# Moving loads of the first quad behind a barrier and to other queues in an attention and feed-forward layer

## The chip, the cores and the metric

The kernel runs on one core of a Trainium2 chip. The time is device microseconds of one execution. It was taken in three runs of the kernel before; a further execution was taken with the hardware profiler, and all rows of the trace are from that one. The engines are PE (TensorE, matmuls; PEld is its weight loads), DVE (VectorE), ACT (ScalarE), POOL (GpSimd) and SP (SyncE, which here only issues DMAs). SPq, ACTq and so on are the engines' instruction queues.

## The reference

A layer with four sequences of 1024 tokens of 256 channels, in float32: attention with 16 heads of 16 channels and binarized weights, then a gated feed-forward network with ternary weights, each with a layer norm ahead and behind it and a residual.

```
x = x + _layernorm(_L0_attn_ref(_layernorm(x, axis=-1), ...), axis=-1)
x = x + _layernorm(_L0_ffn_ref(_layernorm(x, axis=-1), ...), axis=-1)

# attention: Wb = mean|W| per row * sign(W); q, k, v = x @ Wb.T + b, split into heads
att = jax.nn.softmax(jnp.einsum('bhtd,bhsd->bhts', q, k) * scale, axis=-1)
y = jnp.einsum('bhts,bhsd->bhtd', att, v);   return y @ binarize(Wp).T + bp

# feed-forward: h = silu(x @ w1.T * s1) * (x @ w2.T * s2); h = gelu(h @ h1.T * t1)
# h = gelu(h @ h2.T * t2); return h @ w3.T * s3
```

## The kernel before

The program has three blocks of instructions: `project`, `attention` and `tail_ffn`. A barrier stands at the end of each: every engine runs its own list of the block, drains, and waits until all have. The engines run their lists in order; they wait for each other by semaphores, and a DMA adds 16 to its semaphore when it has landed.

`project` is the head. It takes the first sequence in two blocks of 512 tokens (u = 0, 1), normalises it, turns it and makes queries, keys and values. Queries and keys are split into a high and a low part (HI, LO) of fewer bits each: ACT copies the high part (`high_of_qk`), DVE subtracts it for the low part (`low_of_qk`). They are stored to `qk_scr` in DRAM and read back in another shape, as rows of 16 channels by tokens, into the tiles `q_st[0]` and `k_st[0]` of the first quad (a quad is four heads). `load_rows(eng, z, part, u)` does that for queries (z = 0) or keys (z = 1), one part and one token block: four DMAs of 64 KB for HI, two for LO, each issued by `load_row` (L199). SP issues all of them but the keys of u = 1, which ACT issues. Values are scaled by DVE, get their bias on POOL (`bias_v`) and go from `v_aug` to `v_st[0]` by `load_first_v`, on SP's queue. The head also computes a bound on the scores: squares, column sums on PE, maxima on DVE, a square root on ACT (L671), spread by PE (L748), written as `shift` by DVE (L560), and put into one row of `q_st[0]` by two DMAs (L477), which are the last that SP issues in the block. ACT ends the block with a dummy exponential (`warm`), whose table it loads ahead of it.

`attention` runs in turns, 64 for each sequence, eight for each quad and half of the queries. In turn t PE makes the scores of 128 keys against 512 queries for four heads (`scores`, L1153), ACT takes the exponential (L1308), and PE multiplies these by the values two turns later (`pv`, L1167). After eight turns DVE copies the sums `y_ps` out (`copy_y`, L1333) and PE may start the next eight. Between the turns, at places written out by hand, the projections of the next sequence are made: PE's transposes and projections, DVE's splitting (`split_qk`, L1372 to L1388), SP's stores of the parts (`store_part`, L963). In `split_qk` the tile of a part is used again two columns later, so DVE waits there for the store. In some turns DVE checks the bits of a chunk of feed-forward weights (`check_w`, L1340 and L1343) that SP has copied within DRAM (`to_scratch`) and loaded (`load_w`, which waits for that copy in L940).

SP's list behind the barrier, in order: the load of the next block's x (`load_xb`, L957), two stores of values (L1040), the store of `shift` (L1042), four stores of the second half of query and key parts (L1045), then the loads of quad 1 (`load_quad`), the first weight chunk, and from there what each turn asks for. PE waits ahead of its first score for `loaded[0]`, 16 for each of 24 row loads, and for `m_loaded[0]`, the shift rows:

```
if s == 0 and tb == 0:
    pe.wait_ge(loaded[u], loads_of(g))
    pe.wait_ge(m_loaded[u], m_loads_of(g))
```

and ahead of the first value matmuls for both loads of values, by one semaphore. In turns 0 to 7 the scores read queries of the first 512 tokens, in turns 8 to 15 of the second; in turns 4 to 7 and 12 to 15 they read keys and values of the second 512 tokens.

Of the kernel before, what the change touches and what calls it, by code (L numbers as in the profile page):

```python
# [10 lines left out]
ACT = mybir.ActivationFunctionType  # L11
# [4 lines left out]
BATCH, SEQ, DIM = 4, 1024, 256  # L16
# [128 lines left out]
class First:  # L145
# [4 lines left out]
    v_loaded: object  # L150

# [69 lines left out]
FIRST_EXTRA = STACK_LOADS - 1  # L221
# [6 lines left out]
def loads_of(g):  # L228
    return 16 * (QUAD_LOADS * (g // 2 + 1) + (FIRST_EXTRA if g % 2 == 0 else 0))


def layer(nc, x, attn_w, attn_wT, attn_b, attn_b_rows, ffn_w, ffn_s, ffn_s3, out):
# [14 lines left out]
    with ExitStack() as keep, ExitStack() as until_ffn:  # L247
# [32 lines left out]
        with ExitStack() as until_w:  # L280
            first = First(
                part=[[until_w.enter_context(nc.sbuf_tensor(f"part{s}{u}", [P, QK, BLK], F32R)) for u in range(BATCH_BLOCKS)]
                      for s in range(2)],
                v_aug=[until_w.enter_context(nc.sbuf_tensor(f"v_aug{u}", [P, HEADS // QUAD, TILES, QUAD, VCOLS], F32))
                       for u in range(BATCH_BLOCKS)],
                v_stored=keep.enter_context(nc.semaphore("first_v_stored")),
                v_loaded=keep.enter_context(nc.semaphore("first_v_loaded")),
            )
            spent = project(nc, x, attn_w, attn_wT, attn_b, attn_b_rows, ffn_s, ffn_s3, c, qk_scr, v_scr, m_scr, quads, first)
# [23 lines left out]
def project(nc, x, attn_w, attn_wT, attn_b, attn_b_rows, ffn_s, ffn_s3, const, qk_scr, v_scr, m_scr, quads,  # L313
# [7 lines left out]
    with ExitStack() as ctx:  # L321
# [95 lines left out]
        def load_rows(eng, z, part_of, u):  # L417

            st = (quads.q, quads.k)[z][0]
            for n, i in enumerate(i for i in range(PARTS) if PART[z][i] == part_of):  # L420
                for hh in range(2):
                    load_row(eng, qk_scr, st, z, i, (hh + n + z) % 2, 0, quads.loaded[0], slice(u * BLK, (u + 1) * BLK))
# [5 lines left out]
        def _(sp):  # L428
# [3 lines left out]

            def load_first_v(u):
                sp.wait_ge(aug_done, u + 1)
                sp.dma_start(quads.v[0][:, TILES * u:TILES * (u + 1), :],
                             v_aug[u][:, 0, :, :, :].rearrange("p t j n -> p t (j n)")).then_inc(first.v_loaded, 16)
# [22 lines left out]
            load_rows(sp, 0, HI, 0)  # L459
            sp.wait_ge(high_by_act, 1)  # L460
            store(HI, 1, 0, hi_stored)
            load_rows(sp, 1, HI, 0)
# [3 lines left out]
            load_rows(sp, 0, LO, 0)  # L466
            load_rows(sp, 1, LO, 0)
            load_first_v(0)
            sp.wait_ge(hi_stored, 16 * BATCH_BLOCKS)
            load_rows(sp, 0, HI, 1)  # L470
            sp.wait_ge(lo_stored, 16)
            load_rows(sp, 0, LO, 1)
            load_first_v(1)
# [93 lines left out]
        def _(pool):  # L567
# [14 lines left out]

            pool.memset(ident[:, :], 0.0).then_inc(filled, 1)
# [29 lines left out]
            for u in range(BATCH_BLOCKS):  # L613
                bias_v(u)

        @block.scalar
        def _(act):
# [47 lines left out]
            high_of_qk(0, 1)  # L665
            act.wait_ge(rows_set, ROWS_SET)
            act.wait_ge(rows_by_pool, ROWS_SET)
            act.wait_ge(hi_stored, 16 * BATCH_BLOCKS)
            load_rows(act, 1, HI, 1)
            act.wait_ge(top_done, 3)  # L670
            act.activation(bound[:, :], product[:, :], ACT.Sqrt).then_inc(root_done, 1)  # L671
            act.wait_ge(lo_stored, 16)
            load_rows(act, 1, LO, 1)
            high_of_qk(1, 1)
            act.activation(warm[:, :], eps[:, :], ACT.Exp)
# [77 lines left out]
def attention(nc, const, qk_scr, v_scr, m_scr, y_scr, ffn_w, w_scr, sum_scr, W, quads, first, x, tail_in, inv_scr, spent):  # L753
# [12 lines left out]
    with ExitStack() as ctx:  # L766
# [141 lines left out]
        def _(sp):  # L908
# [7 lines left out]
            def most_of_rows(b):  # L916

                g = b * QUADS_OF_BATCH
                if b == 0:
                    sp.wait_ge(stored, 16 * REST_STORES)  # L920
                    sp.wait_ge(first.v_stored, 16 * (BATCH_BLOCKS + 1))
                sp.wait_ge(loaded[0], loads_of(g))
# [114 lines left out]

            load_xb(0)
# [79 lines left out]
        def _(pe):  # L1118
# [20 lines left out]
            def scores(turn):  # L1139
# [4 lines left out]
                if s == 0 and tb == 0:  # L1144
                    pe.wait_ge(loaded[u], loads_of(g))
                    pe.wait_ge(m_loaded[u], m_loads_of(g))
                for pp in range(PAIRS):
# [9 lines left out]
            def pv(turn):  # L1157
# [4 lines left out]
                if turn == 0:  # L1162
                    pe.wait_ge(first.v_loaded, 16 * BATCH_BLOCKS)
# [1217 lines left out]
```

## Time and profile before

| | us |
|---|---|
| three runs: median (lowest to highest) | 1169.46 (1166.7 to 1173.56) |
| the profiled execution | 1167.74 |
| its span in the trace | 1166.0 |
| PE busy | 1130.3 (97%) |
| ACT busy | 922.5 (79%) |
| DVE busy | 749.4 (64%) |
| POOL busy | 97.0 (8%) |
| first score matmul | 39.25 |
| last exponential of attention | 538.3 |

The span runs from the first to the last instruction of the trace. A timeline row gives start, duration, engine, line and operation; in brackets stands how long the engine was idle ahead of it and what ended that. A merged row (x4) runs from the start of the first to the end of the last. A DMA on an engine's queue (SPq, ACTq) shows how long its issue took, not its landing. The granted clock (PEclk) is TensorE's, as a share of 2.4 GHz. The DMA share is the busy time of the 16 DMA engines.

### The profile page before, as it was taken

Reading aid. Unit: us, or ns where it says so; the run is one execution under the profiler, and the core shown is the slowest. Engines: PE = TensorE matmul, PEld = TensorE weight load, DVE = VectorE, ACT = ScalarE, POOL = GpSimd, SP = SyncE. Lnnn points to the kernel's source line nnn. Section 1 sums busy time; section 2 is a strip of 40 time slices with the busy share of each in tenths; the row PEclk is TensorE's granted clock in tenths of the full one; section 3 lists DMA queues with packets and bytes.
Section 4 is the critical chain, followed back from the end, with each engine's and each line's share of the span. In section 5 each row is a group of like instructions: output and inputs, shape, how many; then the busy total and the mean of one; then the engine's idle time right before and its main releaser. Section 6 shows DMA issues by size and latency. Waiting matters only on the chain.

```text
span 1166.0 us, 21113 instructions
## 1 busy us (share of the span) xinstructions
PE 1130.3 (97%) x8241; PEld 769.6 (66%) x8241; DVE 749.4 (64%) x1162; ACT 922.5 (79%) x1218; POOL 97.0 (8%) x140
## 2 busy tenths in 40 slices
PE   6699999999999999998999999999999999999997
PEld 4233333333333322324999999999999999999997
DVE  8354524363345436795876878768778687687666
ACT  6689999999999999996676676667756766677665
POOL 6001000101010100010010000010100000101000
PEclk9799999999999999999999999999999999999999
DMA  5989768996879859954332430433324314333031
GB/s 187 242 213 236 189 101 188 219 224 105 166 166 198 178 97 224 266 159 174 109 110 76 145 128 22 153 137 109 113 71 145 128 32 168 113 109 131 15 127 56
DMA packets 67319, 167.03 MB, mean 143 GB/s; under 512 B 10390, under 2 KB 27414, under 8 KB 61062
## 3 DMA queue, kind: packets, MB, share of 16 engines
q1 hardware_dynamic: 66924, 165.18, 52.9%
q8 instruction: 70, 1.15, 0.4%
q10 hardware_dynamic: 288, 0.39, 0.2%
q14 instruction: 37, 0.30, 0.1%
HBM read 122.21 MB, written 52.43 MB: 150 GB/s over the span
## 4 chain that ended last, share of the span: by engine, by line
PE 52%; DVE 1%; issue 0%; ACT 0%; ACTq 0%
PE ffn_ps L1893 36%; PE ffn_ps L1831 5%; PE ffn_ps L1832 5%; PE ffn_ps L1906 5%; PE side_ps L1798 1%; PE side_ps L1806 1%; DVE ln_stats L2242 0%; DVE o_sb L2253 0%; DVE o_sb L2250 0%; DVE o_sb L2240 0%; ACT op_hi L2008 0%; DVE ln_mean_var L2244 0%; DVE ln_rstd L2248 0%; DVE op_lo L2148 0%; ACTq L2001 0%
## 5 line engine op out<-in xcount | busy, mean ns | idle before, releaser
L1308 ACT ACTIVATE probs<-s_ps 128x1024 f32<-128x1024 f32 x512 | 475.3, 1140 | 29.0 <-PE s_ps L1153 28.2
L1167 PE MATMUL y_ps<-probs,v_st 128*17 128x512 f32 x2048 | 270.3, 600 | 4.3 <-ACT probs L1308 2.1
L1893 PE MATMUL ffn_ps<-op_hi,W 128*128 128x256 f32 x1024 | 240.4, 279 | 0.0
L1893 PE MATMUL ffn_ps<-op_lo,W 128*128 128x256 f32 x1024 | 240.4, 279 | 0.0
L1153 PEld LDWEIGHTS s_ps<-q_st,k_st 50*128 50x128 f32 x1024 | 88.1, 185 | 208.9 <-ACT probs L1308 171.9
L2148 DVE TENSOR_TENSOR op_lo<-feed,op_hi 128x1024 fp32r<-128x1024 f32 x144 | 175.3, 1222 | 67.7 <-ACT op_hi L2008 67.6
L1153 PE MATMUL s_ps<-q_st,k_st 50*128 50x512 f32 x1024 | 207.1, 469 | 8.4 <-DMA q_st<-shift 7.9
L1893 PEld LDWEIGHTS ffn_ps<-op_lo,W 128*128 128x128 f32 x1024 | 192.6, 188 | 0.3
L1893 PEld LDWEIGHTS ffn_ps<-op_hi,W 128*128 128x128 f32 x1024 | 192.4, 188 | 0.3
L2008 ACT ACTIVATE op_hi<-feed 128x1024 fp32r<-128x1024 f32 x144 | 151.2, 1055 | 50.0 <-DVE feed L2166 21.9
L1893 PE MATMUL ffn_ps<-op_lo,sums_of_w 128*128 128x256 f32 x768 | 180.7, 279 | 0.0
L1893 PE MATMUL ffn_ps<-op_hi,sums_of_w 128*128 128x256 f32 x768 | 180.6, 279 | 0.0
L1893 PEld LDWEIGHTS ffn_ps<-op_lo,sums_of_w 128*128 128x128 f32 x768 | 144.5, 188 | 0.0
L1893 PEld LDWEIGHTS ffn_ps<-op_hi,sums_of_w 128*128 128x128 f32 x768 | 144.3, 188 | 0.0
L2037 ACT ACTIVATE feed<-feed,scales 128x256 f32<-128x256 f32 x192 | 86.9, 501 | 29.8 <-DVE feed L2191 15.1
L1831 PE MATMUL ffn_ps<-x_hi,W 128*128 128x512 f32 x256 | 99.8, 390 | 2.8 <-issue 2.8
L1832 PE MATMUL ffn_ps<-x_lo,W 128*128 128x512 f32 x256 | 99.7, 389 | 0.0
L1975 ACT ACTIVATE gate<-ffn_ps,scales 128x512 f32<-128x512 f32 x64 | 43.9, 688 | 64.3 <-PE ffn_ps L1832 64.3
L1167 PEld LDWEIGHTS y_ps<-probs,v_st 128*17 128x17 f32 x2048 | 34.5, 95 | 82.0 <-issue 72.6
L1333 DVE COPY y_sb<-y_ps 128x512 f32<-128x512 f32 x32 | 22.1, 690 | 103.1 <-PE y_ps L1167 103.1
L2141 DVE SCALAR_TENSOR_TENSOR feed<-ffn_ps,scales,gate 128x512 f32<-128x512 f32 x64 | 47.0, 747 | 32.3 <-PE ffn_ps L1832 32.3
L1906 PE MATMUL ffn_ps<-W,op_hi 128*128 128x256 f32 x256 | 62.0, 284 | 0.6 <-DVE op_lo L2148 0.6
(207 smaller groups left out, 1310.0 us busy)
## 6 DMA issues: line engine op xcount, KB each, us to landing
sums_of_w<-sum_scr SPq DMA_DIRECT2D x48, 1024.0 KB, 5.1
k_st<-qk_scr SPq DMA_DIRECT2D x90, 128.0 KB, 6.6
q_st<-qk_scr SPq DMA_DIRECT2D x90, 128.0 KB, 7.1
w_scr<-ffn_w SPq DMA_DIRECT2D x16, 704.0 KB, 7.8
W<-w_scr SPq DMA_DIRECT2D x16, 704.0 KB, 5.9
y_scr<-y_sb SPq DMA_DIRECT2D x32, 256.0 KB, 2.9
qk_scr<-y SPq DMA_DIRECT2D x24, 256.0 KB, 6.8
qk_scr<-sums SPq DMA_DIRECT2D x24, 256.0 KB, 7.7
```

The costliest lines, as they stand in the source:

```text
L1153: i = pe.matmul(s_ps[a % 3][:, hh, :], k_st[u][rows, pp, s * P:(s + 1) * P], q_st[u][rows, pp, tb * BLK:(tb + 1) * BLK], start=True, stop= ...
L1167: i = pe.matmul(y_ps[32 * j:32 * j + VCOLS, :], v_st[g % 2][:, s, VCOLS * j:VCOLS * (j + 1)], probs[(PAIRS * turn + j // 2) % PROBS][:, j ...
L1308: act.activation(probs[a % PROBS][:, :, :], s_ps[a % 3][:, :, :], ACT.Exp, scale=SCALE)\
L1831: pe.matmul(dst, w, x2_hi[:, c, :].bitcast(form), start=(c == 0), stop=False)
L1832: mm = pe.matmul(dst, w, x2_lo[:, c, :].bitcast(form), start=False, stop=(c == CT - 1))
L1893: mm = pe.matmul(dst[:, a * HB:(a + 1) * HB], w, part[slot][:, kt // 2, cols].bitcast(form), start=(fresh and kt == 0 and a == 0 and part ...
L1906: mm = pe.matmul(dst, part[o % RING][:, s // 2, tokens].bitcast(form), w, start=(first and part is op_hi), stop=(last and part is op_lo))
L1975: act.activation(gate[n % 2][:, :], bank[BANK_ORDER[2 * n % 6]][:, :], ACT.Silu, scale=scales[:, S1_AT + n:S1_AT + n + 1]).then_inc(gate_d ...
L2008: act.activation(op_hi[o % RING][:, :, :], operand(o), ACT.Copy).then_inc(op_hi_done, 1)
L2037: g = act.activation(dst[:, cols], src[:, cols], ACT.Gelu, scale=scales[:, at:at + 1])
L2141: dve.scalar_tensor_tensor(dst, bank[BANK_ORDER[(2 * n + 1) % 6]][:, :].rearrange("p (j t) -> p j t", j=2), scales[:, S2_AT + n:S2_AT + n ...
L2148: dve.tensor_tensor(op_lo[o % RING][:, :, :], operand(o), op_hi[o % RING][:, :, :].bitcast(F32), ALU.subtract)\
```

## The change

- The second half of the first quad's queries (u = 1, six DMAs) is no longer loaded by SP in the head. SP loads it behind the barrier, ahead of everything else there, on a semaphore of its own, `q_late`; PE waits for it in turn 8.
- The second half of the keys stays on ACT's queue, on a semaphore `k_late`; PE waits for it in turn 4.
- The two loads of values move from SP to POOL, each behind the addition that it needs, on two semaphores; PE waits for the second in the value matmuls of turn 4.
- ACT's order at the end of the head: the last copy comes first, then two of the four HI loads, the square root, the two others, the dummy exponential with its table load, and the two LO loads last.
- The count for the first score goes from 24 row loads to 12.

```diff
-FIRST_EXTRA = STACK_LOADS - 1
+LATE_LOADS = 2 * PARTS
+FIRST_LESS = QUAD_LOADS - 2 * LATE_LOADS
...
-    return 16 * (QUAD_LOADS * (g // 2 + 1) + (FIRST_EXTRA if g % 2 == 0 else 0))
+    return 16 * (QUAD_LOADS * (g // 2 + 1) - (FIRST_LESS if g % 2 == 0 else 0))
...
-        def load_rows(eng, z, part_of, u):
+        def load_rows(eng, z, part_of, u, done, copies=(0, 1)):
             st = (quads.q, quads.k)[z][0]
             for n, i in enumerate(i for i in range(PARTS) if PART[z][i] == part_of):
                 for hh in range(2):
-                    load_row(eng, qk_scr, st, z, i, (hh + n + z) % 2, 0, quads.loaded[0], slice(u * BLK, (u + 1) * BLK))
+                    if n in copies:
+                        load_row(eng, qk_scr, st, z, i, (hh + n + z) % 2, 0, done, slice(u * BLK, (u + 1) * BLK))
...
             sp.wait_ge(lo_first_stored, 16)
-            load_rows(sp, 0, LO, 0)
-            load_rows(sp, 1, LO, 0)
-            load_first_v(0)
-            sp.wait_ge(hi_stored, 16 * BATCH_BLOCKS)
-            load_rows(sp, 0, HI, 1)
-            sp.wait_ge(lo_stored, 16)
-            load_rows(sp, 0, LO, 1)
-            load_first_v(1)
+            load_rows(sp, 0, LO, 0, quads.loaded[0])
+            load_rows(sp, 1, LO, 0, quads.loaded[0])
             sp.wait_ge(shift_done, 1)
...
+            def load_first_v(u):
+                pool.wait_ge(aug_done, u + 1)
+                pool.dma_start(quads.v[0][:, TILES * u:TILES * (u + 1), :],
+                               v_aug[u][:, 0, :, :, :].rearrange("p t j n -> p t (j n)")).then_inc(first.v_loaded[u], 16)
...
             for u in range(BATCH_BLOCKS):
                 bias_v(u)
+                load_first_v(u)
...
             high_of_qk(0, 1)
+            high_of_qk(1, 1)
             act.wait_ge(rows_set, ROWS_SET)
             act.wait_ge(rows_by_pool, ROWS_SET)
             act.wait_ge(hi_stored, 16 * BATCH_BLOCKS)
-            load_rows(act, 1, HI, 1)
+            load_rows(act, 1, HI, 1, first.k_late, copies=(0,))
             act.wait_ge(top_done, 3)
             act.activation(bound[:, :], product[:, :], ACT.Sqrt).then_inc(root_done, 1)
+            load_rows(act, 1, HI, 1, first.k_late, copies=(1,))
+            act.activation(warm[:, :], eps[:, :], ACT.Exp)
             act.wait_ge(lo_stored, 16)
-            load_rows(act, 1, LO, 1)
-            high_of_qk(1, 1)
-            act.activation(warm[:, :], eps[:, :], ACT.Exp)
+            load_rows(act, 1, LO, 1, first.k_late)
...
+            for i in range(PARTS):
+                for hh in range(2):
+                    load_row(sp, qk_scr, q_st[0], 0, i, hh, 0, first.q_late, slice(BLK, SEQ))
             load_xb(0)
...
+                if turn == TILES:
+                    pe.wait_ge(first.k_late, 16 * LATE_LOADS)
+                if turn == ST:
+                    pe.wait_ge(first.q_late, 16 * LATE_LOADS)
...
-                if turn == 0:
-                    pe.wait_ge(first.v_loaded, 16 * BATCH_BLOCKS)
+                if turn in (0, TILES):
+                    pe.wait_ge(first.v_loaded[turn // TILES], 16)
```

## Rows read from the trace of the kernel before

**Rows 1.** Busy time by stretch: each engine (instructions), then PEclk, DMA share, GB/s.

```profile
38.00:40.00 2.00, 0.75 (x4) 0.71 (x6) 0.00 (x0) 0.00 (x0) 0.36 (x5) 0.50 0.50 119
40.00:73.00 33.00, 32.50 (x200) 10.45 (x196) 12.68 (x28) 30.08 (x32) 1.23 (x2) 0.89 1.04 285
46.00:48.00 2.00, 2.00 (x14) 0.32 (x14) 0.15 (x1) 1.55 (x2) 0.00 (x0) 0.71 1.08 414
100.00:200.00 100.00, 99.94 (x685) 32.82 (x687) 45.60 (x84) 95.26 (x103) 4.19 (x4) 1.00 0.78 181
```

**Rows 2.** SP's queue at the barrier: a tile row (ns min/median/max), then timeline.

```profile
L435 SPq DMA_DIRECT2D v_st<-v_aug x2: 476/504/533, 30.8 to 34.3; - x2
...
31.37 2.92 SPq L199 DMA_DIRECT2D q_st<-qk_scr  x6
34.86 1.44 SPq L477 DMA_DIRECT2D q_st<-shift  x2
37.08 0.39 SPq L957 DMA_DIRECT2D zn<-x  x1
```

**Rows 3.** Drains at the end of `project`, by source line: ns, start in us.

```profile
L321 POOLq DRAIN  x1: 3051/3051/3051, 27.4 to 27.4; - x1
...
L321 ACTq DRAIN  x1: 2512/2512/2512, 32.8 to 32.8; - x1
L321 DVEq DRAIN  x1: 1258/1258/1258, 33.9 to 33.9; - x1
L321 SPq DRAIN  x1: 509/509/509, 36.4 to 36.4; - x1
```

**Rows 4.** ACT's timeline at the end of the head.

```profile
26.56 1.04 ACT L636 ACTIVATE part<-qk 128x1024 fp32r<-128x1024 f32 x1
28.91 1.96 ACTq L199 DMA_DIRECT2D k_st<-qk_scr  x4
30.92 0.20 ACT L671 ACTIVATE bound<-product 1x1 f32<-1x1 f32 x1 [3.32 <-issue]
```

**Rows 5.** DVE's and POOL's timeline in the head.

```profile
24.26 1.93 DVE L508 TENSOR_TENSOR part<-qk,part 128x1024 fp32r<-128x1024 f32 x1 [0.67 <-ACT part L636]
...
29.29 0.20 DVE L555 TENSOR_SCALAR product<-top_qk 1x1 f32<-1x1 f32 x1
...
31.42 0.75 DVE L560 TENSOR_SCALAR shift<-zeros,xT_ps 16x1024 fp32r<-16x1024 f32 x1 [1.75 <-PE xT_ps L748]
32.09 1.20 DVE L508 TENSOR_TENSOR part<-qk,part 128x1024 fp32r<-128x1024 f32 x1
...
25.07 5.29 POOL L580 TENSOR_TENSOR v_aug<-v_aug,bias_row 128x1024 f32<-128x1024 f32 x2
```

**Rows 6.** PE at the barrier: timeline, then the branch ahead of the scores by source line.

```profile
39.25 1.65 PE L1153 MATMUL s_ps<-q_st,k_st 50*128 50x512 f32 x6 [7.87 <-DMA q_st<-shift]
...
L1286 PEldq COMPARE_BRANCH  x4: 327/330/378, 38.0 to 417.3; - x4
```

**Rows 7.** SP behind the barrier: its waits from 0 to 90 us, then timeline.

```profile
SPq L940 <- DMA w_scr<-ffn_w: 4.0, 1, 4.0
...
65.50 1.28 SPq L963 DMA_DIRECT2D qk_scr<-y  x1
```

**Rows 8.** DVE and PE around turn 18, timeline.

```profile
73.58 0.43 DVE L1377 CAST y<-pj_qk 128x512 fp32r<-128x512 f32 x1 [0.18 <-DMA qk_scr<-sums]
...
78.42 0.68 DVE L1333 COPY y_sb<-y_ps 128x512 f32<-128x512 f32 x1
...
79.25 1.05 PE L1167 MATMUL y_ps<-probs,v_st 128*17 128x512 f32 x8 [1.61 <-DVE y_sb L1333]
```

**Rows 9.** PE's first value matmuls, timeline; a stretch between attention and the rest.

```profile
43.72 1.91 PE L1167 MATMUL y_ps<-probs,v_st 128*17 128x512 f32 x8
...
541.00:542.00 1.00, 0.00 (x0) 0.00 (x0) 0.49 (x1) 0.00 (x0) 0.00 (x0) 1.00 0.00 0
```

**Rows 10.** PE's transposes in turn 4, timeline.

```profile
49.53 0.66 PE L1181 MATMUL p_ps<-ident,zn 128*128 128x128 f32 x4
```

More of the change, by code:

```diff
@@ L150 @@
     v_loaded: object
+    q_late: object
+    k_late: object
 def x_by_block(x):
@@ L286, in layer @@
                 v_stored=keep.enter_context(nc.semaphore("first_v_stored")),
-                v_loaded=keep.enter_context(nc.semaphore("first_v_loaded")),
+                v_loaded=[keep.enter_context(nc.semaphore(f"first_v_loaded{u}")) for u in range(BATCH_BLOCKS)],
+                q_late=keep.enter_context(nc.semaphore("first_q_late")),
+                k_late=keep.enter_context(nc.semaphore("first_k_late")),
             )
@@ L431, in store @@
                              part[s][u][:, 2 * c:2 * c + 2, :].bitcast(F32)).then_inc(done, 16)
[L433 to L436, printed above, removed]
             for u in range(BATCH_BLOCKS):
@@ L458, in _ @@
             sp.wait_ge(hi_stored, 16)
-            load_rows(sp, 0, HI, 0)
+            load_rows(sp, 0, HI, 0, quads.loaded[0])
             sp.wait_ge(high_by_act, 1)
             store(HI, 1, 0, hi_stored)
-            load_rows(sp, 1, HI, 0)
+            load_rows(sp, 1, HI, 0, quads.loaded[0])
             sp.wait_ge(low_done, 2)
@@ L921, in most_of_rows @@
                     sp.wait_ge(first.v_stored, 16 * (BATCH_BLOCKS + 1))
+                    sp.wait_ge(first.q_late, 16 * LATE_LOADS)
+                    sp.wait_ge(first.k_late, 16 * LATE_LOADS)
                 sp.wait_ge(loaded[0], loads_of(g))
```

## Prediction

> **What bounds the kernel now.** I read the page first (PE busy for 97% of the span), then PE and DMA by stretches. From 100 to 200 us PE is busy for 99.94 of 100 us at a granted clock of 1.00 [rows 1]; such a stage gets shorter only if it starts earlier. So the question is what the head is worth, and whether an earlier start is still there when that stage begins. The timeline by engine shows the head. PE stands idle for 7.87 us ahead of the first score at 39.25 us, and the last thing it waits for is the DMA of the shift row [rows 6]. SP issues that DMA at 34.86 us, behind two loads of values and six row loads of late queries [rows 2]. The drains of the engines at the end of the first block show who reaches the barrier last: SP at 36.4 + 0.51 = 36.9 us, ahead of it ACT at 35.35, DVE at 35.12 and POOL at 30.43 [rows 3]. SP's first issue behind the barrier stands at 37.08. So the head ends with SP's queue, and the change empties that queue.
>
> I then read the 40 us behind the first score for waits of PE that were not there because of SP. The DMA engines are full: a share of 1.04 from 40 to 73 us, with a hole just ahead of it, 0.50 at 38 to 40 us [rows 1]. In that time SP stands 4.0 us at the copy of the first weight chunk (L940) and then issues the first store of query parts at 65.50 [rows 7]. DVE needs that store's landing for its cast at 73.58, does two weight checks behind it and copies y at 78.42; PE waits 1.61 us for that copy, until 79.25 [rows 8]. **This is the second place where the time is set**: a chain through full DMA engines, SP and DVE that PE meets in turn 18.
>
> **The change part by part.**
>
> ScalarE. The last copy (1.06 us) moves up into ACT's pause: the copy before ends at 26.56 + 1.04 = 27.60, the row loads start at 28.91 [rows 4]. 1.31 us of cover, so nothing, with 0.25 us to spare; without cover the row loads would be late by what is missing. The square root waits behind four issues of 1.96 us together and starts at 30.92, though its input, DVE's product, ends at 29.49 [rows 4, 5]. Behind two issues it starts at 28.91 + 0.98 = 29.9: **-1.0 us**. The table load and the dummy exponential then run while the last two loads wait for their store; these are issued at 31.9 as before, so ACT drains at about 32.8 instead of 35.35.
>
> DVE. The shift (0.75 us) starts at 30.4 instead of 31.42 and the two subtractions follow without the pause between them, 1.20 us and about as much: 31.15 + 2.4 = 33.55. But the same subtraction took 1.93 us at 24.26, while POOL was at work [rows 5], and POOL now works longer. So DVE drains between 33.55 and 35.0 (both subtractions at 1.93). I take 33.6, since POOL's second addition should end at about 31.5.
>
> SP. Removed ahead of the shift are two loads of values (0.50 each) and six query loads (2.92 together) [rows 2]. The load before them ends by 30.8 [rows 2], the shift is ready at 31.15, so the shift's DMAs are issued at 31.2 instead of 34.86 and SP drains at 36.9 - 3.7 = 33.2.
>
> GpSimd. Two issues are added between and behind its additions; POOL issues no DMA in this trace. From below, the same transfers on SP's queue take 0.50 [rows 2]. From above I take 1.28, the dearest issue among the rows [rows 7]. POOL's two additions end at 30.36 [rows 5] and it drains at 30.43, so with the issues it drains between 31.4 and 33.0. I take 31.4, because the same transfer is the nearest row; then DVE is last. Below nothing it can't be: the issues stand between POOL's own instructions. The Trainium skill (DMA: Bandwidth & Descriptors, "Latency and other measured facts") puts the first byte of a GpSimd DMA at about 1 us; as an estimate that is a drain at 32.4, which changes nothing. No run here shows it.
>
> So the barrier opens at about 33.7 instead of 37.0: **-3.3 us**, bounds -1.9 (both subtractions slow) and -3.6 (SP alone). PE's branch behind the barrier ends at 38.4, 1.4 us behind it [rows 6]; that is the floor for the first score, 35.1. The shift landed 4.4 us behind its issue, with a longer queue ahead of it; at the same delay it lands at 35.6. First score at 35.6 instead of 39.25: a **lead of 3.6 us**, bounds 1.9 and 4.1.
>
> Late loads and new waits. PE waits for the late keys in turn 4 and for the late queries in turn 8, and all its later work and ACT's exponentials are queued behind these. The transposes of turn 4 stood at 49.53 before, 10.3 us behind the first score [rows 10], so at about 46 now. The keys are issued as early as before (by 32.7) and queries by 33.7 + 2.9 = 36.6, with 4.4 us to landing, like the shift. Both waits cost nothing, with 5 us of cover and more; if the landings took 5 us longer, the late keys would be the first to cost. SP now has 2.9 us of query loads ahead of everything behind the barrier: the load of the next block's x, the stores of values and shift, four stores of parts, the loads of quad 1, the weight chunks. The x load is issued at 36.6 instead of 37.08, only 0.5 earlier. PE's transposes ask for it 3.6 us earlier, so whatever cover they had shrinks by 3.1 us, and PE may wait there. A loss up to the lead itself is made up in turn 18, where PE has to wait anyway (below).
>
> Where the lead goes. All transfers are still made, and the DMA engines were full from 40 to 73 us [rows 1]. The stores that DVE waits for can land earlier only by the idle time that the change fills: the hole at 38 to 40 us, 2.0 x 0.5 = 1.0 us at most, 0.5 if it merely moves with the x load. I take 0.8. So DVE casts at 72.8, copies y at 77.6, and PE goes on at 79.25 - 0.8 = 78.45. PE comes there 3.6 us earlier and waits 1.61 + 3.6 - 0.8 = 4.4 us. **The sum is -0.8 us, not -3.6**; what is late next is the landing of the part stores. Bounds: +0.5 (barrier barely earlier, so the x load later and a larger hole) and -1.0. Behind turn 18 the stage is bound by PE, so the 0.8 stays.
>
> On the profiled execution, 1167.74 (span 1166.0), that is 1166.9. It lies 1.7 below the median of the three runs; on the median, 1169.46, it is **1168.7**.
>
> **The rivals.**
>
> Clock. PE now waits 4.4 us in turn 18. Before the first score it had stood idle 7.87 us, and the granted clock was 0.50 at 38 to 40, the lower level of 1.2 GHz; between attention and the rest PE does nothing from 541 to 542 us and the clock stays 1.00, which is 2.4 GHz [rows 1, 6, 9]. 4.4 us lies between these, so either can come. If it falls, each turn at half clock costs at least the difference in the value matmuls, 1.91 at 43.72 against 1.05 at 79.25 [rows 8, 9], 0.86 us. The clock came back within 46 to 48 us (0.71 there), some 3.5 us after the value matmuls began at 43.72, so two turns: +1.7. Then -0.8 + 1.7 = +0.9, 1170.4.
>
> Lead kept. If the copy of the weight chunk ends earlier by as much as SP starts earlier (row loads that run faster apart from each other), turn 18 brings no new wait: -3.6, 1165.9. For it: SP's 4.0 us at L940 are a wait for landing alone. Against it: the share of 1.04.
>
> GpSimd last: slower than before, and the change not doing what it says. If its two issues take over 36.9 - 30.4 = 6.5 us together, 3.2 each, POOL's drain opens the barrier no earlier than before. Then the query loads stand in front of x, the DMA engines run dry before they arrive, and all behind them is 0.5 to 2.9 us later: about +1.6, 1171.1. For it: none of its prices is in the trace, and POOL and DVE disturbed each other at 24.26 [rows 5]. Against it: 3.2 us is six times the same transfer on SP's queue. The Trainium skill (SBUF — State Buffer, "SBUF: two separate sides") has a rule that speaks for it: GpSimd cannot write a DMA's descriptors while VectorE holds the port that they share. By that rule the second issue would wait for DVE's last subtraction, 33.55, and POOL would drain at about 34.1: the barrier 0.5 later, still ahead of 37.0, so the sum would be -0.5. The trace cannot show it.
>
> **How the numbers follow.** Forecast 0.43 (1168.7), clock 0.27 (1170.4), lead kept 0.15 (1165.9), GpSimd last 0.15 (1171.1). These lie within 5.2 us. The three runs of before spread from 1166.7 to 1173.56, so a median of a few has some 1.5 us of its own to either side: 1164.4 to 1172.6. 0.5% is 5.8 us, about what a measurement of this kernel can tell from no change; only the lead kept with a low draw (0.06) or GpSimd far dearer than its bound (0.05) leaves it: faster 0.06, same 0.89, slower 0.05.
>
> **What the profile of the changed kernel would show.** SP's shift DMA at 31.2 and its first query load behind the barrier at 33.7; DVE with the last drain; the first score at 35.6; no wait of PE on late keys or queries; DMA share near 1 at 38 to 40; the y copy at about 77.6, and ahead of the value matmuls of turn 18 an idle time of 4 to 5 us on PE in place of 1.61. A granted clock under 1.00 behind that wait is the clock rival; no longer wait there is the lead kept; POOL's drain behind DVE's by microseconds is the third. The prediction is wrong if the first part store, at 65.50 before, is issued over 2 us earlier, or if the barrier doesn't open before 35.

## The result, and the profile after

The changed kernel is slower by some 0.4%: a median of 1175.58 us in 8 runs against 1168.89 us of the kernel before, a ratio of 1.0044 with a 95% interval of 1.0026 to 1.0062. The forecast was 1168.7, the range ended at 1172.6. The profiled execution of the changed kernel took 1179.15 us (span 1177.4), the longest of the 8, so its span shows 11.4 us more than before, of which some 4.8 come from two later places that the last fence of this section deals with.

How the first block ends shows in the drains of the engines at the barrier, here of the changed kernel by source line (duration in ns, start in us):

```profile
L326 DVEq DRAIN  x1: 3985/3985/3985, 31.0 to 31.0; - x1
L326 POOLq DRAIN  x1: 4022/4022/4022, 32.4 to 32.4; - x1
L326 ACTq DRAIN  x1: 150/150/150, 32.9 to 32.9; - x1
L326 SPq DRAIN  x1: 495/495/495, 34.2 to 34.2; - x1
```

GpSimd's timeline there (start, duration), and behind it the summary of its two value loads by their tile (us from issue to landing):

```profile
29.14 0.75 POOL L580 DMA_DIRECT2D v_st<-v_aug  x1 [0.31 <-POOL v_aug L575]
29.91 2.18 POOL L575 TENSOR_TENSOR v_aug<-v_aug,bias_row 128x1024 f32<-128x1024 f32 x1
32.40 0.56 POOL L580 DMA_DIRECT2D v_st<-v_aug  x1 [0.31 <-POOL v_aug L575]
```

```profile
DMA to landing us min/median/max: 3.9/4.2/4.6
```

The drains of ACT, SP and DVE end at 33.06, 34.65 and 34.97 (PE drained before them, at 30.96). GpSimd's issues are cheap (0.75 and 0.56), the second is over at 32.96; but its drain, begun at 32.37, lasts until 32.37 + 4.02 = 36.39. The second load, issued at 32.40, lands 3.9 us later, at 36.3. **GpSimd's drain ended when its DMA had landed**, and it is the last of the five. SP's first issue behind the barrier is the first line of the next fence (SP's timeline): 36.63, where [rows 2] had 37.08.

```profile
36.63 3.83 SPq L201 DMA_DIRECT2D q_st<-qk_scr  x6
40.51 0.43 SPq L961 DMA_DIRECT2D zn<-x  x1
...
56.86 0.63 SPq L940 DMA_DIRECT2D w_scr<-ffn_w  x1
...
69.61 0.59 SPq L967 DMA_DIRECT2D qk_scr<-y  x1
```

The six query loads now stand behind a barrier that came only 0.45 us earlier, so the x load comes 3.4 us later than before. Stretches of 2 us of the changed kernel, with the DMA share as the last column but one:

```profile
34.00:36.00 2.00, 0.00 (x0) 0.00 (x0) 0.91 (x1) 0.00 (x0) 0.00 (x0) 0.50 0.73 131
36.00:38.00 2.00, 0.00 (x0) 0.00 (x0) 0.48 (x1) 0.00 (x0) 0.00 (x0) 0.50 0.12 31
38.00:40.00 2.00, 1.65 (x6) 0.89 (x6) 0.00 (x0) 1.04 (x2) 0.36 (x5) 0.50 0.50 139
40.00:42.00 2.00, 1.72 (x6) 0.71 (x6) 0.00 (x0) 2.00 (x3) 0.00 (x0) 0.50 0.27 53
42.00:44.00 2.00, 2.00 (x10) 0.30 (x10) 0.00 (x0) 2.00 (x3) 0.00 (x0) 0.50 0.57 160
44.00:46.00 2.00, 2.00 (x12) 0.66 (x12) 0.89 (x3) 1.24 (x2) 0.00 (x0) 0.50 1.09 384
```

Where before there was one hole of 2 us [rows 1], the share now lies at 0.12 to 0.57 for 8 us, from 36 to 44. All behind that is late: the copy of the weight chunk by 2.85 us (54.01 before), the first part store by 4.1 [rows 7]. The chain ends in turn 18, where DVE's cast waits for the landing of the part stores (`sums` is the second of a pair); the timelines of DVE (cast and y copy) and PE in the changed kernel:

```profile
77.54 0.43 DVE L1388 CAST y<-pj_qk 128x512 fp32r<-128x512 f32 x1 [3.80 <-DMA qk_scr<-sums]
...
82.37 0.68 DVE L1344 COPY y_sb<-y_ps 128x512 f32<-128x512 f32 x1
...
83.19 1.91 PE L1178 MATMUL y_ps<-probs,v_st 128*17 128x512 f32 x8 [5.23 <-DVE y_sb L1344]
85.03 1.22 PE L1164 MATMUL s_ps<-q_st,k_st 50*128 50x512 f32 x4
```

The cast, the y copy and the value matmuls stand 3.95 us later than in [rows 8]. Up to there PE had lost 0.33 us: its scores of turn 18 start at 77.23, before at 76.90. (The first score was 1.12 us earlier, at 38.13, but the clock came back 1 us later, in the stretch from 48 to 50 instead of 46 to 48, and the transposes of turn 4 waited 0.33 us for x.) It then waits 5.23 us instead of 1.61, and its value matmuls take 1.91 instead of 1.05. The stretches of the changed kernel show why, and show the two later places:

```profile
80.00:82.00 2.00, 0.00 (x0) 0.00 (x0) 1.90 (x4) 0.00 (x0) 0.00 (x0) 1.00 0.48 178
82.00:84.00 2.00, 0.81 (x4) 0.18 (x8) 1.97 (x4) 0.00 (x0) 0.00 (x0) 0.62 0.05 18
86.00:88.00 2.00, 2.00 (x10) 0.15 (x8) 0.00 (x0) 1.87 (x2) 0.00 (x0) 0.50 1.01 115
90.00:92.00 2.00, 2.00 (x17) 1.31 (x13) 0.57 (x1) 0.93 (x2) 0.00 (x0) 1.00 1.10 123
...
522.00:526.00 4.00, 4.00 (x22) 1.00 (x15) 3.56 (x7) 1.94 (x2) 0.00 (x0) 0.60 0.20 70
553.00:557.00 4.00, 3.65 (x9) 2.89 (x10) 0.00 (x0) 1.18 (x2) 0.00 (x0) 0.57 0.89 315
```

The first of the two later stretches in the kernel before:

```profile
522.00:526.00 4.00, 4.00 (x32) 1.27 (x28) 3.60 (x8) 4.00 (x6) 0.00 (x0) 1.00 0.22 84
```

The granted clock fell to 0.50 (1.2 GHz) from 82 to 89 us. So the loss adds up: 0.33 us at turn 18's scores, 3.6 of longer wait, and 2.7 of slower turns behind it; the first exponential of turn 48 starts at 145.29, before at 138.65: **+6.6 us**. That is close to the 6.7 between the medians; the ratio of 1.0044 is 5.1 us. (The whole head of this execution starts 0.58 us later than that of the kernel before, ahead of all that was edited, so of the 6.6 some 6.1 are the change's.) The falls at 522 and 553 add 3.2 and 1.6 to this one execution. They aren't the change's: the kernel before with one part alone (e2 below), whose turn 18 is as before, shows falls in the same two places of its work, at 516 and 546, and e4 shows neither.

### The profile page after: what moved, and what is told of

It reads as the page before. It is cut to its first block, busy times and chain, and to the rows that moved or that the text cites. A ratio compares the mean times of both kernels' runs of the same rounds, so it can differ in the third digit from the quotient of the medians.

```text
span 1177.4 us, 21116 instructions
## 1 busy us (share of the span) xinstructions
PE 1137.8 (97%) x8241; PEld 772.2 (66%) x8241; DVE 750.3 (64%) x1162; ACT 923.0 (78%) x1218; POOL 98.4 (8%) x142
## 4 chain that ended last, share of the span: by engine, by line
PE 52%; DVE 1%; issue 0%; ACT 0%; ACTq 0%
PE ffn_ps L1904 36%; PE ffn_ps L1842 5%; PE ffn_ps L1843 5%; PE ffn_ps L1917 5%; PE side_ps L1809 1%; PE side_ps L1817 1%; DVE ln_stats L2253 0%; DVE o_sb L2264 0%; DVE o_sb L2261 0%; DVE o_sb L2251 0%; ACT op_hi L2019 0%; DVE ln_mean_var L2255 0%; DVE ln_rstd L2259 0%; DVE op_lo L2159 0%; ACTq L2012 0%
## 5 line engine op out<-in xcount | busy, mean ns | idle before, releaser
L1178 PE MATMUL y_ps<-probs,v_st 128*17 128x512 f32 x2048 | 273.6, 607 | 9.5 <-DVE y_sb L1344 7.3
L2152 DVE SCALAR_TENSOR_TENSOR feed<-ffn_ps,scales,gate 128x512 f32<-128x512 f32 x64 | 47.2, 747 | 35.5 <-PE ffn_ps L1843 35.5
```

The lines of the kernel that those rows point to most:

```text
L1178: i = pe.matmul(y_ps[32 * j:32 * j + VCOLS, :], v_st[g % 2][:, s, VCOLS * j:VCOLS * (j + 1)], probs[(PAIRS * turn + j // 2) % PROBS][:, j ...
L2152: dve.scalar_tensor_tensor(dst, bank[BANK_ORDER[(2 * n + 1) % 6]][:, :].rearrange("p (j t) -> p j t", j=2), scales[:, S2_AT + n:S2_AT + n ...
```

## The experiments

The theory after this first look: GpSimd's drain waits for its DMA and holds the barrier (A); behind it the six query loads stand ahead of everything that SP has to do (A2); turn 18 takes the loss, through the part store; the clock adds to it (C). The kernels below are compared with the kernel before, run beside them. The head starts up to 1.1 us later in one execution than in another, ahead of all that was edited (DVE's product at 29.29 before, at 29.29 to 30.36 in the others), so the table counts from that product. Its columns: SP's first issue behind the barrier, the y copy of turn 18 and the first exponential of turn 48, each less the product's start; PE's wait ahead of turn 18's value matmuls (us, as all before it); the ratio to the kernel before.

| kernel | barrier | y copy | PE wait | turn 48 | ratio [95%] |
|---|---|---|---|---|---|
| before | 7.79 | 49.13 | 1.61 | 109.36 | 1 |
| changed | 6.76 | 52.50 | 5.23 | 115.42 | 1.0044 [1.0026, 1.0062] |
| e1 values on SP | 4.99 | 50.45 | 5.43 | 114.55 | 1.0022 [1.0006, 1.0039] |
| e10 values behind barrier | 4.40 | 49.95 | 5.28 | 114.08 | 1.0003 [0.9989, 1.0017] |
| e11 one value load on GpSimd | 5.31 | 51.25 | 5.74 | 114.22 | 1.0015 [0.9998, 1.0031] |
| e4 x first | 6.54 | 51.08 | 3.17 | 112.76 | 1.0022 [1.0003, 1.0041] |
| e6 weight chunk later | 7.15 | 46.68 | none | 107.71 | 0.9982 [0.9964, 0.9999] |
| e7 13 matmuls in the wait | 6.62 | 51.97 | 1.77 | 113.58 | 1.0058 [1.0038, 1.0078] |
| e12 21 matmuls in the wait | 6.91 | 52.10 | under 0.3 | 113.79 | 1.0011 [0.9996, 1.0026] |
| e2 only values on GpSimd | 7.89 | 48.87 | 1.49 | 109.12 | 1.0011 [0.9994, 1.0028] |
| e3 only late loads | 6.32 | 51.65 | 5.26 | 114.47 | 1.0035 [1.0021, 1.0049] |
| e5 only ScalarE | 7.87 | 50.74 | 1.47 | 110.98 | 0.9994 [0.9979, 1.0009] |
| e8 before, chunk later | 7.97 | 48.44 | none | 109.41 | 0.9990 [0.9976, 1.0003] |
| e9 three edits | 4.93 | 43.94 | none | 104.95 | 0.9956 [0.9941, 0.9972] |

A trace is one execution, and the ratios of kernels whose traces agree lie up to 0.5% apart (e7 and e12); steps are read from the traces, and only e9's gain stands well clear of all the others. Among the kernels with late query loads whose turn 18 wasn't edited, the ratio rises with the y copy: e10, e1, e4, e11, e3 and the changed kernel, whose y copies go from 49.95 to 52.50, have 1.0003, 1.0022, 1.0022, 1.0015, 1.0035 and 1.0044; only e11 is out of order, by less than its interval is wide.

### GpSimd's drain: e1, e10, e11

e1 puts both loads of values back on SP's queue:

```diff
             for u in range(BATCH_BLOCKS):
                 bias_v(u)
-                load_first_v(u)
...
             load_rows(sp, 1, LO, 0, quads.loaded[0])
+            load_first_v(0)
+            load_first_v(1)
             sp.wait_ge(shift_done, 1)
```

> The changed kernel with one part undone: both loads of values go back to SP's queue, ahead of the shift; GpSimd issues no DMA. Theory A (GpSimd's drain lasts until its DMA has landed, 36.4 us in the changed kernel, and that holds the barrier): POOL's drain ends by 32.2, the barrier opens at 34.5 to 35.2 (SP or VectorE last) instead of 36.5, the first query load behind it stands at 34.6 to 35.3 and the x load at 38.5 to 39.2 instead of 40.51, the y copy of turn 18 near 80 instead of 82.37. Time about 2 us under the changed kernel, 1172.5 to 1174.5, still over the kernel before, since x is still 1.5 to 2 us later than there. Theory B (the drain is only seen to end then, and something else holds the barrier): barrier still at 36.5, time 1175.5.

GpSimd's drain ended at 28.34 + 3.06 = 31.40, SP was last with 35.02, and the query loads start at 35.24, counted from the product 1.8 us earlier than in the changed kernel. The y copy follows by 2.05 us. Theory A holds, and the time stays over that of the kernel before, as expected.

e10 leaves the loads on GpSimd, but behind the barrier:

```diff
             for u in range(BATCH_BLOCKS):
                 bias_v(u)
-                load_first_v(u)
...
+            for u in range(BATCH_BLOCKS):
+                pool.dma_start(quads.v[0][:, TILES * u:TILES * (u + 1), :],
+                               first.v_aug[u][:, 0, :, :, :].rearrange("p t j n -> p t (j n)"))\
+                    .then_inc(first.v_loaded[u], 16)
             pool.sem_clear(spent)
```

> The changed kernel, but GpSimd issues the two loads of values as its first instructions behind the barrier instead of between and behind its additions ahead of it. Theory A (it is the drain that makes the DMA dear): POOL drains by 32.5, the barrier opens at 34.9 to 35.3 (VectorE or SP last), first score at 36.7 to 37.3, x issued at 38.8 to 39.2, y copy of turn 18 near 80.8; the same 1.5 to 3 us under the changed kernel as with the values on SP, 1172.5 to 1174. Rival (a DMA of GpSimd is dear or late wherever it stands): PE waits for values at its first value matmuls, or the barrier isn't earlier; 1175 or more.

The barrier was the earliest of these four kernels (changed, e1, e10, e11), the loads landed 3.2 and 4.3 us behind their issue, and PE waited for none of it. So a DMA of GpSimd isn't dear in itself; ahead of a barrier it is. The timelines of SP and DVE in e10:

```profile
54.70 0.63 SPq L934 DMA_DIRECT2D w_scr<-ffn_w  x1
...
79.79 0.68 DVE L1342 COPY y_sb<-y_ps 128x512 f32<-128x512 f32 x1
```

Here the barrier is 3.4 us earlier than in the kernel before, which is what the prediction had counted on. The weight copy is issued 24.86 us behind the product all the same, in the kernel before 24.72 (54.01 - 29.29), it takes 11.2 us to land instead of 10.5, and the y copy comes 0.8 later: the lead of the barrier is used up on SP's queue. By the ratio e10 can't be told from the kernel before; its profiled execution, 1174.83 us, is one of the three slowest of twelve.

e11 leaves one load on GpSimd, the earlier one:

```diff
             for u in range(BATCH_BLOCKS):
                 bias_v(u)
-                load_first_v(u)
+                if u == 0:
+                    load_first_v(u)
...
             load_rows(sp, 1, LO, 0, quads.loaded[0])
+            load_first_v(1)
             sp.wait_ge(shift_done, 1)
```

> The changed kernel with the second load of values back on SP, ahead of the shift; GpSimd issues the first one alone, ahead of its second addition. Theory A (the drain ends 0.1 us behind the landing of GpSimd's last DMA): that DMA lands at 33.0 to 33.8 as in the changed kernel, so POOL's drain ends at 33.2 to 33.9, no longer last; barrier at 34.9 to 35.3, time 1172.5 to 1174. Rival (the drain is long by a fixed time behind an issue, or by VectorE's work): its end stays at 36 or later, and the barrier with it.

In e11, GpSimd's drain by source line; its issue in the timeline; and the landings by tile (min: SP's load, max: GpSimd's):

```profile
L326 POOLq DRAIN  x1: 4317/4317/4317, 28.5 to 28.5; - x1
```

```profile
28.54 0.74 POOL L586 DMA_DIRECT2D v_st<-v_aug  x1 [0.30 <-POOL v_aug L581]
```

```profile
DMA to landing us min/median/max: 4.0/4.1/4.2
```

The load lands at 28.54 + 4.2 = 32.7 and the drain ends at 32.87, while GpSimd's second addition, begun at 29.31, was over at 31.50. The drain follows the landing, not the issue and not DVE, whose subtractions end at 34.3 here.

### What SP does behind the barrier: e3, e4, e2

e3 is the kernel before with the late loads alone (the diff of the change without the lines on values and on ScalarE's order).

> The kernel before with one part of the change alone: the query loads behind the barrier, ahead of the x load (and PE's waits for late queries and keys); values stay on SP, ScalarE's order is the old one. Theory A2 (what costs is SP's queue behind the barrier, 3.8 us of query loads ahead of x, stores and the copy of the weight chunk, whoever opens the barrier): barrier at 35.4 to 35.7 (ScalarE or SP last), x issued at 39.2 to 39.6, first part store near 68, y copy near 81, PE waits 4 to 5.5 us in turn 18 and the clock falls there; time 3 to 5 us over the kernel before. Theory G (the loss of the changed kernel is GpSimd's drain alone): no loss, within 1 us of the kernel before.

The timelines of SP and PE in e3:

```profile
35.61 3.45 SPq L201 DMA_DIRECT2D q_st<-qk_scr  x6
39.10 0.43 SPq L961 DMA_DIRECT2D zn<-x  x1
...
81.76 1.91 PE L1178 MATMUL y_ps<-probs,v_st 128*17 128x512 f32 x8 [5.26 <-DVE y_sb L1344]
```

GpSimd issues nothing here, the barrier is 1.5 us earlier than before, and yet x is 2.0 later, PE waits 5.26 us, and the kernel is as slow as the changed one within the intervals. Theory G falls: **the query loads at the head of SP's queue are the part that costs**, and GpSimd's drain isn't needed for the loss. What the barrier decides is how much of the cost is paid back: here it opens 1.5 us earlier than before (ScalarE and VectorE drain last, at 35.4 and 35.1), in e10 3.4 us earlier, and there the ratio shows no loss.

e4 puts the x load first:

```diff
+            load_xb(0)
             for i in range(PARTS):
                 for hh in range(2):
                     load_row(sp, qk_scr, q_st[0], 0, i, hh, 0, first.q_late, slice(BLK, SEQ))
-            load_xb(0)
```

> The changed kernel, but SP issues the load of the next block's x ahead of the six late query loads instead of behind them; all else stays, the barrier too (36.5). Theory A1 (what costs is the x load alone, 3.4 us later than before): x issued at 36.6, the y copy of turn 18 back at 78 to 78.5, no fall of the clock there, time 1168 to 1169. Theory A2 (what costs is the whole of SP's queue, with the stores and the copy of the weight chunk behind the query loads): x at 36.6, but the copy of the weight chunk is still issued near 56.5 (54.01 before) and the first part store near 69 (65.50 before), the y copy at 81 to 82.4, time 1173 to 1175.5. Theory D (six loads behind the barrier cost nothing wherever they stand): 1175.5 as well, but with the part store where it was before.

The timelines of SP and DVE in e4:

```profile
35.85 0.39 SPq L961 DMA_DIRECT2D zn<-x  x1
...
55.88 0.63 SPq L940 DMA_DIRECT2D w_scr<-ffn_w  x1
...
68.13 0.59 SPq L967 DMA_DIRECT2D qk_scr<-y  x1
...
80.39 0.68 DVE L1344 COPY y_sb<-y_ps 128x512 f32<-128x512 f32 x1
```

x is early and the first part store is still 2.6 us later than before. A1 falls: the x load alone isn't the cause. A2 had the y copy at 81 at the earliest and was a little too dark.

e2 is the kernel before with the values alone on GpSimd (the diff of the change without the other lines).

> The kernel before with one part of the change alone: the two loads of values on GpSimd's queue. Theory A (POOL's drain ends when its last DMA has landed, 0.1 us behind it as in the changed kernel): the second issue ends near 31.7, the drain at 34.5 to 35.5; SP, rid of two issues, drains at about 35.9, so both are nearly together and the barrier opens at 35.5 to 36 instead of 37.0. The x load comes about 1 us earlier, the y copy of turn 18 with it, time 0.5 to 1.5 us under the kernel before. So this part costs only beside the others, which take SP and ScalarE out of the way. Theory B (the drain was late in the changed kernel only because VectorE worked beside it): drain by 32.5, the rest the same.

The drains of e2 by source line, and the landings of its value loads:

```profile
L321 POOLq DRAIN  x1: 5161/5161/5161, 32.2 to 32.2; - x1
L321 DVEq DRAIN  x1: 1258/1258/1258, 34.7 to 34.7; - x1
L321 SPq DRAIN  x1: 510/510/510, 36.2 to 36.2; - x1
```

```profile
DMA to landing us min/median/max: 5.0/5.0/5.1
```

The drain ends at 37.38, the second load (issued at 32.24) landed 5.0 us behind its issue, at 37.2. I had given 3 us for that landing, and so a barrier at 36 at the latest, where SP's first issue stands at 37.61; it took 5.0, with the DMA share at 1.09 from 34 to 36 us (0.73 in the changed kernel), and this part gains nothing.

### Turn 18: e6, e8

Both move the wait for the first weight chunk, and its check, behind what turn 18 needs:

```diff
-                    if t in AT_W:
-                        if turn == AT_W[0]:
+                    if (t in AT_W if turn != AT_W[0] else False) or turn == FIRST_W:
+                        if turn == FIRST_W:
...
-                    if t in AT_CHECK:
+                    if (t in AT_CHECK if turn != AT_CHECK[0] else False) or turn == FIRST_CHECK:
...
+FIRST_W, FIRST_CHECK = 14, 19
```

> The changed kernel, but in the first batch SP waits for the first weight chunk and loads it in turn 14 instead of 9, and VectorE checks it in turn 19 instead of 15, so that the first part stores stand ahead of that wait and the y copy of turn 18 ahead of the check. Theory A (the loss is taken in turn 18, through the chain copy of the weight chunk, part store, cast, y copy): the first part store is issued by 64, the cast no longer waits 3.80 us for its landing, PE's 5.23 us in turn 18 go, and the clock doesn't fall at 82 to 89. Time 6 to 8 us under the changed kernel, 1167.5 to 1169.5. Rival (the loss is taken ahead of that, in PE's wait for x in turn 4 and in a late first score): the turn-18 wait goes but the time falls by at most 2 us, 1173.5 or more.

The timelines of SP and PE in e6:

```profile
63.27 0.35 SPq L968 DMA_DIRECT2D qk_scr<-y  x1
...
77.67 0.73 PE L1165 MATMUL s_ps<-q_st,k_st 50*128 50x512 f32 x4
78.33 1.05 PE L1179 MATMUL y_ps<-probs,v_st 128*17 128x512 f32 x8
```

In e6 the changed kernel keeps its late barrier and its late x, and still loses nothing: no wait, no slow turns, 0.62% faster than the changed kernel by the two ratios. So the whole loss is taken in turn 18. The edit takes two things out of that chain, the wait on SP's queue and DVE's two checks, and doesn't price them one by one: counted from the product, the cast (at 74.20) comes 3.5 us earlier than in the changed kernel and the y copy 5.8.

> The kernel before, but the first weight chunk is waited for and loaded in turn 14 instead of 9 and checked in turn 19 instead of 15. If turn 18 is the second place where the time is set: the first part store by 63.5, no wait ahead of the cast, the 1.61 us of PE ahead of the value matmuls of turn 18 go, time 1.4 to 1.8 us under the kernel before. If that wait is made up elsewhere: same as before.

In the kernel before, the 1.61 us of PE go as well, and the ratio leans that way, but by the trace no time is gained at turn 48 (109.41 against 109.36). Its first 17 turns took longer: the second exponential of turn 17 starts 1.8 us later, counted from the product. All of that is there by turn 6, and the edit begins in turn 14: the granted clock stayed low for longer in this execution, at 0.50 until 52 us, and its mean from 40 to 73 us is 0.81, where [rows 1] have 0.89. The stretch in e8:

```profile
40.00:73.00 33.00, 32.50 (x184) 10.39 (x184) 12.26 (x27) 27.57 (x30) 1.43 (x5) 0.81 0.91 242
```

From turn 18's first exponential to turn 48's e8 takes 59.4 us, the kernel before 61.2 and e6 59.5. So the wait was gained and not made up behind turn 18; in whole executions the interval leaves anything from a gain of 0.24% to a loss of 0.03%.

### The clock: e7, e12

Both give PE matmuls to do in its wait, whose results nobody reads; e12 has 21 of them, as here, e7 13.

```diff
+                if turn == 2 * ST:
+                    pe.wait_ge(probs_ready, PAIRS * (2 * ST + 2))
+                    for _ in range(21):
+                        pe.matmul(s_ps[2][:, 0, :], k_st[1][0:STACK_M, 0, 0:P], q_st[1][0:STACK_M, 0, BLK:SEQ],
+                                  start=True, stop=True)
                 if s == 0 and n:
                     pe.wait_ge(y_copied, n)
```

> The changed kernel with 13 matmuls (50 rows by 512 columns each) into a free score buffer ahead of the value matmuls of turn 18, whose results nobody reads: PE works through most of its 5.23 us wait. Theory C (the wait itself costs about 4 us, the granted clock that falls to 0.50 behind it another 2.5): the clock stays at 1.00 from 82 to 90, the exponentials of turns 18 to 21 come 1.6 us apart as in the kernel before, time 1172.5 to 1174. Rival (the clock is no part of the loss, or falls whatever PE does there): time 1175 to 1176.5. If the 13 matmuls last longer than the wait, up to 1 us is lost.

> As the run with 13 extra matmuls, with 21 of them: at 0.21 us each, as they took there, they last until the y copy is done, so PE has no idle time over 1 us in turn 18. Theory C (the clock falls because PE stands idle there, and costs 2 to 3 us of the loss): granted clock 1.00 from 78 to 92, the exponentials of turns 18 to 21 as close as in the kernel before, so 3.6 us lost there instead of 6.3; time 1172 to 1174. Rival (the clock falls all the same, or the loss stays without it): 1175 or more.

PE's timeline in e12, then its stretches:

```profile
77.95 4.94 PE L1178 MATMUL s_ps<-q_st,k_st 50*128 50x512 f32 x21
83.04 1.83 PE L1183 MATMUL y_ps<-probs,v_st 128*17 128x512 f32 x8
```

```profile
82.00:84.00 2.00, 1.85 (x12) 0.51 (x11) 1.97 (x4) 0.00 (x0) 0.00 (x0) 0.79 0.07 28
84.00:86.00 2.00, 2.00 (x14) 0.55 (x12) 1.75 (x4) 0.30 (x1) 0.00 (x0) 0.50 1.16 257
86.00:88.00 2.00, 2.00 (x18) 0.52 (x20) 0.00 (x0) 1.81 (x3) 0.00 (x0) 0.85 1.02 119
```

In e12 PE has something to do all through, and the clock falls all the same, though for about half as long; turn 48 comes 1.6 us earlier than in the changed kernel, in e7 1.8. The times don't settle it: e7 is as slow as the changed kernel, e12 is faster. So that the clock falls **because** PE stands idle isn't shown, and theory C stands only as far as the cost goes; the matmuls put in aren't PE's usual work either. What makes the clock fall stays open. That it costs 2.7 us in the profiled execution is read from the durations in the rows above, 1.35 for each of two slow turns. How many turns run slow differs: three in e1 and e10, two in e11 and e3, one in e4. That is why turn 48 of e1 and e10 comes only 0.87 and 1.34 us earlier than in the changed kernel, though their y copies are 2.05 and 2.55 earlier.

### ScalarE alone, and the parts together: e5, e9

e5 is the kernel before with ScalarE's new order alone.

> The kernel before with one part of the change alone: ScalarE's last copy ahead of its row loads, the square root behind two of them, the table load ahead of the last two. Step of the prediction: the square root comes 1.0 us earlier and ScalarE drains near 33 instead of 35.35, at no cost; but SP's queue ends the head in this kernel, so the barrier stays at 36.9 to 37.1, the y copy at 78.4, and the time within 1 us of the kernel before. Theory D (the new order of ScalarE harms: the copy delays its row loads): late row loads, first score later, over 1 us slower.

The square root came 1.0 us earlier and ScalarE drained at 33.8; SP drained at 37.97 as ever, and the barrier stands where it was (7.87). By the ratio there is no gain and no harm: theory D falls. In this trace the y copy and turn 48 stand 1.6 us later than before, but so do the first 17 turns of e8, where ScalarE's order is the old one: in both executions the mean granted clock from 40 to 73 us is 0.81 instead of 0.89.

e9 is the changed kernel with the edits of e1, e4 and e6 together.

> The changed kernel with three edits together: values back on SP ahead of the shift, the x load ahead of the late query loads, the first weight chunk in turn 14 and its check in turn 19. If the lead of the head is kept once neither GpSimd's drain, nor the x load, nor the chain into turn 18 takes it: barrier at 35.0, first score at 36.7 to 37.0, second exponential of turn 17 at 75 to 76 (77.50 before), no wait in turn 18; time 4 to 6 us under the kernel before, 1164 to 1166. If PE loses the lead elsewhere in the first 17 turns (late keys or queries, late x split, the lower clock lasting longer): 1167.5 to 1169, as the run with the late weight chunk alone.

The timelines of SP, PE and DVE in e9:

```profile
35.07 0.39 SPq L963 DMA_DIRECT2D zn<-x  x1
35.51 3.10 SPq L202 DMA_DIRECT2D q_st<-qk_scr  x6
...
37.19 1.65 PE L1166 MATMUL s_ps<-q_st,k_st 50*128 50x512 f32 x6 [6.02 <-DMA q_st<-shift]
...
74.08 0.68 DVE L1346 COPY y_sb<-y_ps 128x512 f32<-128x512 f32 x1
...
75.03 0.73 PE L1166 MATMUL s_ps<-q_st,k_st 50*128 50x512 f32 x4
75.70 1.05 PE L1180 MATMUL y_ps<-probs,v_st 128*17 128x512 f32 x8
```

The first score is 2.06 us earlier than [rows 6], the scores of turn 18 (75.03) 1.87, and PE goes straight on. A median of 1165.49 in five executions against 1170.23 us: **4.7 us faster than the kernel before**, and by far the best of all. Of the 4.4 us that the table has at turn 48, 2.7 are there at turn 18's first exponential, and 1.7 come in turn 18. The idea of the change was sound; it needed SP's queue behind the barrier and turn 18 with it. Which of the three edits could be left out no run shows.

## Why the prediction was wrong

- **The first step that failed** is the one on GpSimd: "with the issues it drains between 31.4 and 33.0". The price of the issues was right within the bounds (0.75 and 0.56; 0.50 to 1.28 given), but the drain waits for the landing, 3.9 us behind the issue. So the barrier opened at 36.5, not at 33.7. Without that wait (e10) the barrier is 2.36 us earlier and the y copy 2.55.
- **The second is the term "-0.8"** for the y copy, which became +3.95 (+3.4 counted from the product). It let the stores that DVE waits for move with the idle time of the DMA engines, and took the 2.9 us of query loads off the x load alone. They delay all that SP issues behind them. e10 shows it without the first mistake: its barrier is 3.4 us ahead of the kernel before (3.3 forecast), its x load 0.7 (0.5 forecast), and yet the y copy is 0.8 later and not 0.8 earlier; the hole wasn't filled either, the DMA share is 0.28 from 38 to 40 us and 0.68 from 40 to 42. In the changed kernel the hole became four times as long.
- The upper bound, +0.5 for "barrier barely earlier, so the x load later and a larger hole", had the right case and a price far too small. Counted from the product, the first part store is 2.5 us later than before in e3 and 2.6 in e4, the y copy 2.5 and 2.0, at barriers 1.5 and 1.25 us earlier than before.
- The third rival named that mechanism ("the query loads stand in front of x, the DMA engines run dry") and a time of +1.6. It went wrong on its condition, a price of over 6.5 us for two issues, where a landing was enough, and it left out the clock.
- The clock rival came true behind a wait of 5.23 us (4.4 forecast), at 2.7 us instead of 1.7. Two turns ran slow, as it said, but it had priced the value matmuls alone (0.86 a turn); the scores take 1.22 instead of 0.73, and 2 x (0.86 + 0.49) is 2.7.
- **Right**: turn 18 as the second place where the time is set, the chain part store, cast, y copy, and that PE waits there (e6 takes the wait away, and the loss with it); late keys and queries, for which PE waited nowhere; the square root, 1.0 us earlier against DVE's product, and ScalarE's copy at no cost.
- Mis-sized without effect on the barrier: DVE's shift took 1.68 us, not 0.75, and SP issued its DMAs at 32.67, not at 31.2. DVE drained at 34.97, on the upper bound of 35.0, but not for the reason that stood behind that bound: the two subtractions took 1.2 each, not 1.93.

## What to carry to other kernels

Ahead of a barrier count a DMA of GpSimd until it has landed, not until it is issued; behind the barrier (e10) the same loads kept nobody waiting, and on SP's queue (e1) they cost their issues, 1.2 us for both. Loads that are moved behind a barrier delay what their queue holds behind them, and the price shows where some engine next waits for a store of that queue, here 40 us later. So look for that place first: there a wait moved behind what others need gave back more (e6) than the reordering of the head had promised.

## What the runs showed of the hardware

GpSimd's drain ended 0.1 to 0.2 us behind the landing of its last DMA in every kernel here that issued one ahead of the barrier, such as 36.39 against 36.3, 32.87 against 32.7 (e11), 37.38 against 37.2 (e2). SP's drain doesn't do that: in e11 it ended at 33.57 + 0.51 = 34.08, while the value load that SP had issued at 31.5 landed 4.0 us behind its issue, at 35.5. GpSimd's loads of 136 KB landed 3.2 (e10) to 5.1 us (e2) behind their issue, SP's of the same size 4.0 (e11).

Of the two rules named in the prediction, one can be judged. The Trainium skill (SBUF — State Buffer, "SBUF: two separate sides") lets GpSimd write no descriptors while VectorE holds the shared port. The prediction took DVE's subtractions for such a hold, which the section doesn't say: it names two-port modes for it, and has measured that `tensor_tensor`, the subtractions' operation, didn't stall a DMA. The trace agrees: the second issue ran at 32.40 to 32.96 with DVE's subtractions from 32.57 on, and its load landed no later than the first (3.9 against 4.6 us). The same section calls the port an exclusive lock, and in the other direction the trace agrees too: DVE's shift, begun at 30.96 while GpSimd's addition ran until 32.09, ended at 32.64, 0.55 behind it; in e11 it ended 0.54 behind the addition, and in the kernel before, where the addition was over at 30.36 and the shift began at 31.42, it took 0.75 [rows 5].

Between the head and the last microseconds of the span, the granted clock fell behind turn 18's wait in every kernel that waited 3 us or more there and in both that filled the wait. It also fell near 520 us (changed kernel and e2) and near 550 us (ten of the fourteen traces) in some executions and not in others, where the work is the same.
